# Rows of the query, key and feature stacks in order (dimension, head) in a decoder layer

### Which function is being tuned?

```python
x = x + attention(layernorm(x))          # 16 heads of 16, 512 tokens
x = x + mlstm(layernorm(x), ctx, ctx)    # 4 heads
x = x + experts(layernorm(x))            # 8 experts, hidden 1024, sigmoid gates

# in attention, for each head
q_prime = exp(xq @ proj.T - diag_q - max_m(...)) + 1e-4      # 24 random features
k_prime = exp(xk @ proj.T - diag_k - max_nm(...)) + 1e-4
g_scores = q_prime @ k_prime.T * SCALE + mask                # feature scores, window 128
l_scores = q @ k.T * SCALE + mask                            # dots, window 128
out = (softmax(l_scores - log_norm) - relu(g_scores) * g_prime_scale) @ v \
      + (q_prime @ cumsum(k_prime x v)) * g_prime_scale
```

### What was edited?

Columns of the query and key projection are permuted on the host, so that rows of the transposed blocks stand in order (dimension, head). Features stand as (group of 4 heads, feature, head in the group). A stack row of eight heads is then 4 KB in one piece in DRAM, and two of the three row blocks come with one load: four loads per half chunk, with the same bytes, in place of six. Feature stores have pieces of 1 KB in place of 512 bytes. VectorE's reductions and broadcasts over features now step over elements; the key logits become a subtraction, with a small product ahead of it. A selection mask of 128x64 drawn by GpSimd gives way to one of 128x4 that VectorE reduces from the identity.

```diff
-    f_dram = nc.dram_tensor("f_dram", [NT, 2, NHALF, 2, NG // 2, P, P], F32, kind="Internal").ap()
+    f_dram = nc.dram_tensor("f_dram", [NT, 2, NHALF, 2, P, NG // 2, P], F32, kind="Internal").ap()
...
-        kf = sb("kf", [P, NT, H, MP])
+        kf = sb("kf", [P, NT, NG, MP, HG])
...
+        def real(f, t):
+            return f[:, t, :, 0:M, :].rearrange("p g m h -> p g (m h)")
+        def by_head(flat):
+            return flat.rearrange("p (g m h) -> p g m h", m=MP, h=HG)[:, :, 0:M, :]
+        def over_m(v):
+            return v.rearrange("p (g h) -> p g h", h=HG).unsqueeze(2).to_broadcast([P, NG, M, HG])
+        def per_head(v):
+            return v.rearrange("p (g h) -> p g h", h=HG)
+        def feature_slot(h):
+            return h // HP * HP + h % HG * 2 + h % HP // HG
...
-                for j, dst, srcs in ((0, qs[:, hs, :], (0, 1, 0)), (2, ks[:, hs, c % 2, :], (0, 0, 1))):
-                    for r, s in enumerate(srcs):
-                        sp.dma_start(dst[DH * r:DH * r + DH, :, :].bitcast(F32),
-                                     qk_dram[c, s, j + half, :, :].rearrange("(h d) n -> d h n", d=DH))\
-                          .then_inc(qs_loaded[half], 16)
+                for dst, j, pair, single in ((qs[:, hs, :], half, 0, 2), (ks[:, c % 2, hs, :], 2 + half, 1, 0)):
+                    both, high = dst[DH * pair:DH * (pair + 2), :, :], dst[DH * single:DH * (single + 1), :, :]
+                    sp.dma_start(both.bitcast(F32), qk_dram[c, :, j, :, :].rearrange("s (d h) n -> s d (h n)", d=DH))\
+                      .then_inc(qs_loaded[half], 16)
+                    sp.dma_start(high.bitcast(F32), qk_dram[c, 0, j, :, :].rearrange("(d h) n -> d (h n)", d=DH))\
+                      .then_inc(qs_loaded[half], 16)
...
-                        sp.dma_start(f_dram[c, w, half, :, :, :, :].rearrange("s g p n -> p (s g) n"),
-                                     fhl[:, w, half, :, :, :].rearrange("p s g n -> p (s g) n").bitcast(F32))                          .then_inc(f_stored[half], 16)
+                        sp.dma_start(f_dram[c, w, half, :, :, :, :].rearrange("s p g n -> p s (g n)"),
+                                     fhl[:, w, half, :, :, :].rearrange("p s g n -> p s (g n)").bitcast(F32))\
+                          .then_inc(f_stored[half], 16)
...
-                for w, dst, srcs in ((0, qfs[:, hs, :], (0, 1, 0)), (1, kfs[:, hs, c % 2, :], (0, 0, 1))):
-                    for r, s in enumerate(srcs):
-                        sp.dma_start(dst[M * r:M * r + M, :, :].bitcast(F32),
-                                     f_dram[c, w, half, s, :, :, :].rearrange("g (h m) n -> m (g h) n", m=MP)[0:M, :, :])\
-                          .then_inc(fs_loaded[half], 16)
+                for w, dst, pair, single in ((0, qfs[:, hs, :], 0, 2), (1, kfs[:, c % 2, hs, :], 1, 0)):
+                    both, high = dst[M * pair:M * (pair + 2), :, :], dst[M * single:M * (single + 1), :, :]
+                    src = f_dram[c, w, half, :, :, :, :].rearrange("s (m h) g n -> s m (h g n)", m=MP)
+                    sp.dma_start(both.bitcast(F32), src[:, 0:M, :]).then_inc(fs_loaded[half], 16)
+                    sp.dma_start(high.bitcast(F32), src[0, 0:M, :]).then_inc(fs_loaded[half], 16)
...
-                nc.vector.tensor_reduce(sq[:, t, :], sqt[:, t % 2, :].rearrange("p (h d) -> p h d", d=DH),
-                                        AX.X, ALU.add).then_inc(sq_read, 1)
+                nc.vector.tensor_reduce(sq[:, t, :].rearrange("p (j h) -> p j h", h=HP),
+                                        sqt[:, t % 2, :].rearrange("p (j d h) -> p j h d", d=DH, h=HP), AX.X, ALU.add).then_inc(sq_read, 1)
...
-                nc.vector.scalar_tensor_tensor(kf[:, t, :, 0:M], sq[:, t, H:2 * H].unsqueeze(2).to_broadcast([P, H, M]),
-                                               -0.5 * SCALE, xk, ALU.mult, ALU.add).then_inc(evac_of("xdk", t), 1)
+                link(nc.vector.tensor_scalar(sq[:, t, H:2 * H], sq[:, t, H:2 * H], 0.5 * SCALE, None, ALU.mult))
+                nc.vector.tensor_tensor(kf[:, t, :, 0:M, :], xk, over_m(sq[:, t, H:2 * H]), ALU.subtract).then_inc(evac_of("xdk", t), 1)
                 wait_evac(dve, "xdk", t)
-                link(nc.vector.tensor_reduce(mk[:, t, :], kf[:, t, :, 0:M], AX.X, ALU.max))
+                link(nc.vector.tensor_reduce(per_head(mk[:, t, :]), kf[:, t, :, 0:M, :].rearrange("p g m h -> p g h m"), AX.X, ALU.max))
...
-                    pe.wait_ge(qs_loaded[u // (H // 4)], 96 * (c + 1))
+                    pe.wait_ge(qs_loaded[u // (H // 4)], 64 * (c + 1))
...
-                                           ks[:, h, :, :].rearrange("p s n -> p (s n)"),
+                                           ks[:, :, h, :],
...
-                    ins = nc.tensor.matmul(dst[:, i * 256:i * 256 + slots(c) * P], qfs[:, h, :],
-                                           kfs[:, h, 0:slots(c), :].rearrange("p s n -> p (s n)"), start=True, stop=True)
+                    ins = nc.tensor.matmul(dst[:, i * 256:i * 256 + slots(c) * P], qfs[:, feature_slot(h), :],
+                                           kfs[:, 0:slots(c), feature_slot(h), :], start=True, stop=True)
...
+    order = np.arange(3 * D)
+    order[0:2 * D] = order[0:2 * D].reshape(4, HP, DH).transpose(0, 2, 1).reshape(-1)
```

More of the change, by code:

```diff
@@ L300, in decoder_kernel @@
         bo_bc = sb("bo_bc", [P, D])
-        pdh = sb("pdh", [P, HP, MP], F32R)
-        pdl = sb("pdl", [P, HP, MP], F32R)
+        pdh = sb("pdh", [P, NG // 2, MP, HG], F32R)
+        pdl = sb("pdl", [P, NG // 2, MP, HG], F32R)
         win = sb("win", [P, 3, P])
@@ L309, in decoder_kernel @@
         ones = sb("ones", [P, HL])
-        blk = sb("blk", [P, HG * DH])
+        hsel = sb("hsel", [P, HG])
         gk = sb("gk", [P, 2 * KC, 36])
@@ L344, in decoder_kernel @@
         wraw = sb("wraw", [P, 2, PCOLS])
-        qf = wraw[:, :, :].rearrange("p i (t h m) -> p (i t) h m", t=NT // 2, h=H)
-        kf = sb("kf", [P, NT, H, MP])
+        qf = wraw[:, :, :].rearrange("p i (t g m h) -> p (i t) g m h", t=NT // 2, g=NG, m=MP)
+        kf = sb("kf", [P, NT, NG, MP, HG])
         mq = sb("mq", [P, NT, H])
@@ L366, in decoder_kernel @@
         rs = sb("rs", [P, 2, H])
-        ut = sb("ut", [P, H, M])
+        ut = sb("ut", [P, NG, M, HG])
         kvs = sb("kvs", [P, NG, HG * DH])
@@ L394, in decoder_kernel @@
         GW, PT = GP[:, 0, :, :, :, :], GP[:, 1, :, :, :, :]
-        ks, kfs = (split0[0:n, i, :, :].rearrange("p w (h s n) -> p (w h) s n", h=HP, s=2)
+        ks, kfs = (split0[0:n, i, :, :].rearrange("p w x -> p (w x)").rearrange("p (s h n) -> p s h n", s=2, h=H)
                    for i, n in ((0, QROWS), (1, FROWS)))
@@ L417, in decoder_kernel @@
                wqkv_sb[:, :, :].rearrange("p k n -> p (k n)")[:, 0:PCOLS], wraw[:, 0, :], wraw[:, 1, :]]
-        hid = kf[:, :, :, :].rearrange("p t h m -> p t (h m)")
+        hid = kf[:, :, :, :, :].rearrange("p t g m h -> p t (g m h)")
         def slots(c):
             return 1 if c == 0 else 2
+        def real(f, t):
[8 more added lines that the diff above has]
+            return h // HP * HP + h % HG * 2 + h % HP // HG
         def at(name):
@@ L560, in _ @@
             for h in range(HP):
-                sp.dma_start(pd[DH * h:DH * h + DH, h, 0:M], proj).then_inc(proj_loaded, 16)
+                sp.dma_start(pd[h:P:HP, h, 0:M], proj).then_inc(proj_loaded, 16)
             for (kern, c0) in ((igk, 0), (fgk, 32)):
@@ L662, in _ @@
             nc.gpsimd.memset(v_tm[:, :, :, DH:MP], 0.0).then_inc(qkv_cleared, 1)
-            nc.gpsimd.memset(qf[:, :, :, M:MP], 0.0).then_inc(qkv_cleared, 1)
-            nc.gpsimd.memset(kf[:, :, :, M:MP], 0.0).then_inc(qkv_cleared, 1)
+            nc.gpsimd.memset(qf[:, :, :, M:MP, :].rearrange("p t g m h -> p (t g) (m h)"), 0.0).then_inc(qkv_cleared, 1)
+            nc.gpsimd.memset(kf[:, :, :, M:MP, :].rearrange("p t g m h -> p (t g) (m h)"), 0.0).then_inc(qkv_cleared, 1)
             make(nc.gpsimd.memset(nmr[:, :].bitcast(F32), 0.0))
@@ L667, in _ @@
             make(nc.gpsimd.memset(win[:, :, :], 1.0 - SCALE))
-            make(nc.gpsimd.memset(blk[:, :], 1.0))
             make(nc.gpsimd.memset(wdT[:, :], 1.0 - SCALE))
@@ L691, in add_eps @@
                 pool.wait_ge(made, t + 1)
-                nc.gpsimd.tensor_scalar(f[:, t, :, 0:M], f[:, t, :, 0:M], FEAT_EPS, None, ALU.add).then_inc(ready, 1)
+                nc.gpsimd.tensor_scalar(real(f, t), real(f, t), FEAT_EPS, None, ALU.add).then_inc(ready, 1)
             def diagonal(name):
@@ L730, in _ @@
             squares(3)
-            bv = blk[:, :].rearrange("p (h d) -> p h d", h=HG)
-            select(bv, [[-MP, HG], [0, DH]], ALU.is_ge, 0.0, 0, 1)
-            select(bv, [[MP, HG], [0, DH]], ALU.is_ge, 0.0, MP - 1, -1)
             for i in (0, 2):
@@ L799, in features_exp @@
                 act.wait_ge(ready, t + 1)
-                nc.scalar.activation(f[:, t, :, 0:M], f[:, t, :, 0:M], ACT.Exp).then_inc(done, 1)
```

(61 more changed lines are left out.)

### What does the profiler show before the change?

The page is one execution under the profiler, slowest core; times in us unless marked ns, Lnnn a source line. Parts: engine busy times, 40 slices in busy tenths (PEclk is TensorE's granted clock), DMA queues, the critical chain, the costliest instruction groups (busy, mean ns, idle before and its releaser), DMA issues.

```text
span 390.9 us, 6460 instructions; the slowest of 8 cores (388.0 to 390.9 us)
## 1 busy us (share of the span) xinstructions
PE 355.7 (91%) x2353; PEld 303.3 (78%) x2353; DVE 227.7 (58%) x493; ACT 202.6 (52%) x451; POOL 100.2 (26%) x141
## 2 busy tenths in 40 slices
PE   6987588869889879988999999999999999999995
PEld 4476366757676657877999889989899898988985
DVE  5488845366596693687466544564644626464423
ACT  4315556256575355314834436765666656566442
POOL 8742822025264344753721000000000000000000
PEclk9998986878999999998999999999999999999999
DMA  6368998974495411221210001543140423300001
GB/s 138 77 156 179 185 141 172 126 155 104 103 181 144 120 57 54 79 85 54 56 54 3 2 0 55 151 120 107 53 151 15 137 80 107 109 1 2 1 2 54
DMA packets 48210, 34.86 MB, mean 89 GB/s; under 512 B 7721, under 2 KB 45873, under 8 KB 48178
## 3 DMA queue, kind: packets, MB, share of 16 engines
q1 hardware_dynamic: 47344, 33.39, 36.8%
q10 hardware_dynamic: 834, 1.05, 1.0%
HBM read 27.61 MB, written 6.82 MB: 88 GB/s over the span
## 4 chain that ended last, share of the span: by engine, by line
PE 70%; DVE 12%; ACT 5%; SPq 3%; POOL 3%; issue 3%; DMA 3%; POOLq 0%; DVEq 0%
PE bankA L1774 10%; PE bankB L1794 7%; PE bankB L1774 6%; PE bankC L1794 6%; PE bankC L1774 6%; PE bankE L1794 4%; PE bankD L1794 4%; PE bankC L1575 3%; PE bankB L1498 2%; SPq L533 2%; ACT E L829 2%; PE bankD L1685 2%; PE bankB L1476 2%; PE bankE L1540 2%; PE bankD L1586 1%
## 5 line engine op out<-in xcount | busy, mean ns | idle before, releaser
L1448 DVE TENSOR_TENSOR hidr<-kf,hidr 128x512 fp32r<-128x512 f32 x64 | 44.8, 700 | 86.9 <-ACT kf L1004 86.8
L756 POOL TENSOR_TENSOR E<-E,GP 128x512 f32<-128x512 f32 (+1 forms) x32 | 37.3, 1170 | 61.8 <-DVE GP L1160 61.5
L1774 PE MATMUL bankA<-qkhl,split 128*128 128x512 f32 (+1 forms) x192 | 44.0, 367 | 0.0
L1002 ACT ACTIVATE hidr<-bankA,b1p 128x512 fp32r<-128x512 f32 (+1 forms) x32 | 20.3, 635 | 37.3 <-PE bankA L1774 37.3
L1774 PEld LDWEIGHTS bankA<-qkhl,split 128*128 128x128 f32 x192 | 31.3, 189 | 4.9 <-issue 0.3
L1794 PEld LDWEIGHTS bankB<-split,hidr 128*128 128x128 f32 x240 | 32.0, 189 | 3.4 <-DVE hidr L1448 1.4
L1794 PE MATMUL bankB<-split,hidr 128*128 128x256 f32 x240 | 33.9, 282 | 0.7 <-DVE hidr L1448 0.7
L1794 PE MATMUL bankC<-split,hidr 128*128 128x256 f32 x240 | 33.9, 282 | 0.0
L974 ACT ACTIVATE GP<-bankC 128x512 f32<-128x512 f32 (+1 forms) x32 | 17.5, 546 | 26.8 <-PE bankC L1575 26.5
L1794 PEld LDWEIGHTS bankC<-split,hidr 128*128 128x128 f32 x240 | 31.0, 191 | 0.1
L1774 PE MATMUL bankB<-qkhl,split 128*128 128x256 f32 (+1 forms) x144 | 29.2, 346 | 1.1 <-DVE qkhl L1290 1.1
(11 more groups left out here) (320 smaller groups left out, 746.3 us busy)
## 6 DMA issues: line engine op xcount, KB each, us to landing
wraw<-in_w SPq DMA_DIRECT2D x16, 512.0 KB, 3.8
split<-f_dram SPq DMA_DIRECT2D x48, 96.0 KB
f_dram<-split SPq DMA_DIRECT2D x16, 256.0 KB, 4.3
qk_tm<-in_w SPq DMA_DIRECT2D x8, 512.0 KB, 3.7
wqkv_sb<-in_w SPq DMA_DIRECT2D x8, 512.0 KB, 4.3
split<-qk_dram SPq DMA_DIRECT2D x48, 64.0 KB, 3.6
qk_dram<-qkhl SPq DMA_DIRECT2D x2, 512.0 KB, 4.8
qk_dram<-qkhl_late SPq DMA_DIRECT2D x2, 512.0 KB, 6.6
```

Source lines behind the costliest of these rows:

```text
L756: nc.gpsimd.tensor_tensor(e, e, GW[:, u % 2, :, 0:slots(c), :], ALU.add).then_inc(p_ready, 1)
L1002: nc.scalar.activation(hidr[:, n % RING, 0, i * w:(i + 1) * w], bank("up", n)[:, i * w:(i + 1) * w], ACT.Relu, bias=b1p[:, e, k:k + 1])
L1448: nc.vector.tensor_tensor(hidr[:, n % RING, 1, :], hid[:, n % RING, :], hidr[:, n % RING, 0, :].bitcast(F32), ALU.subtract).then_inc(hid_s ...
L1774: ins = nc.tensor.matmul(dst[:, o:o + chunks * P], w1p[e % 2][w][:, c, k * P:(k + 1) * P], x3[s][:, c, tokens], start=m == 0, stop=m == le ...
```

### What were the times without the change?

| | before |
|---|---|
| times, 3 runs | 392.43, 393.85, 423.17 us |
| median | 393.85 us |
| the profiled execution's own time | 392.64 us |
| its span on the slowest core | 390.9 us |
| TensorE busy | 355.7 us (91%) |
| VectorE busy | 227.7 us (58%) |
| ScalarE busy | 202.6 us (52%) |
| GpSimd busy | 100.2 us (26%) |
| DMA packets | 48210, 34.86 MB; 45873 under 2 KB |
| loads of dots | 48 of 64 KB |
| loads of features | 48 of 96 KB |
| stores of features | 16 of 256 KB |

### What happened to the run time?

Change in run time: +10.0%.

The changed kernel takes 433.35 us, median of 4 runs (429.57 to 434.33), against 393.36 us before. The ratio is 1.1002 with a 95% interval of 1.0964 to 1.104: 10% slower, where 387 us was forecast. (Two slow runs are left out of the ratios, 423.17 us among the times of before and 421.86 us among those of the first experiment, in which the cores of one die show a lower granted clock than the others, 0.825 to 0.88.)

What follows compares the result with a forecast made beforehand. Stack loads were taken to bind in the first two attention chunks, about 30 to 80 us. 6.7 us won minus 0.8 us for VectorE, about 6 us off about 393 us, gave 387 us, range 381 to 393 us.

Steps and rivals of the forecast that it cites:

- 4 KB rows should roughly halve what a load occupies: Stack loads in the first two attention chunks: 4 KB rows replace mostly 512-byte pieces, about 2 us off each landing.
- the rate of the expert stage: Expert stage moved 60 GB/s at share 0.20, about 300 per full share; stack loads 148 GB/s at 99% busy.
- The term for issues and landings: Two chain waits, 30 to 80 us: issues 1.8 and 0.9 us less, landings about 2 us less each; 6.7 us.
- The term for VectorE: Key logits on the chain: a small operation ahead, about 0.2 us four times, costs 0.8 us; strided reductions unchanged at 676 ns.
- The strongest way to a slower end: VectorE's strided operations take twice as long, loads on few partitions win nothing: about 401 us; slower by over 2%: 0.06.
- the 8 us that VectorE was to lose: In the slower case, some 8 us of VectorE chain between 20 and 36 us, stepping over elements, take twice as long.

Runs made afterwards that it cites:

- the first experiment: Changed kernel with each joined load split into its two row blocks, six loads per half chunk, still 4 KB rows: 393.3 us, ratio to before 0.9994.

### Why was the prediction wrong?

**Main cause.** The joined loads were confined to a few DMA engines. The change fetches two of three row blocks with one load, whose source has an outermost dimension of two blocks of 16 or 24 rows. In a stretch of 14 us (84 to 98 us) in which the chain waited for such loads, the DMA share was 0.20, that is 3.2 of 16 engines, at 69 GB/s, and for 80% of it exactly two packets were in flight; TensorE's waits for stack loads rose from 8.2 to 37.4 us. With the same joined loads laid out as 32 or 48 rows in one dimension the kernel took 394.19 us, and with each split in two 393.3 us, against 433.35 us as changed and 393.07 to 393.36 us before. So about 39 of the 40 us hang on the outermost count, not on row length, number of loads or VectorE.

The Trainium skill's page "DMA: Bandwidth & Descriptors" (section "Why a DMA increments its semaphore by 16 and not by 1", How many engines) says that a DMA runs on the largest number of engines up to 16 that divides the slowest dimension of both its sides, which makes two for each joined load. The trace agrees with it by the two packets in flight, though it names no single engine. An estimate with that page's two engines: 16 joined loads of 192 KB and 16 of 128 KB are 5.24 MB, which at 21.6 GB/s for each busy engine, from the row of the stretch, keep two engines busy for about 121 us, most of the time from 21 to 160 us in which stacks are loaded.

**The step that failed: "4 KB rows should roughly halve what a load occupies".** It took the rate of the expert stage, 300 GB/s per full share, for the stack loads, without asking whether a joined load is spread over all engines. It failed twice. First, a joined load used few engines: its 4 KB packets did take only 0.19 us each from 84 to 98 us, but about two at a time. Second, with the loads spread out the gain was small. In the packet records around the first wait on core 0, eight packets of 512 bytes took 0.41 us before (47 to 52 us), and one of 4 KB took 0.31 us with each joined load split in two (48 to 53 us): a quarter less, not half. From 44 to 76 us that kernel moved 171 GB/s at a share of 0.91, against 146 at 0.90 before, 17% more; with the joined loads in one dimension it was 156 GB/s at 0.91. Nor does rate per share follow the size of the pieces: split loads in pieces of 512 bytes and 1 KB moved 152 GB/s at a share of only 0.57. What limits the spread-out loads stays open.

**What followed from it.** Everything queued behind was held up: two feature stores stand on the chain with 9.12 and 10.01 us, and issues of single loads that took 0.44 us at the least took over 3 us, so SyncE itself came late. TensorE was also granted less clock, a mean of 0.929 for 0.964 on the slowest core: 0.71 from 105 to 113 us, between its levels of 1.2 and 2.4 GHz, after a wait of 14 us in which it was busy for 7.67 us. It was busy 13.0 us more for the same products, and busy time times mean granted clock is nearly the same, 342.9 us before and 342.5 us after. Waits (29.2 us) and busy time (13.0) add up to 42.2 us, for 40.6 us of span.

**The term for issues and landings, 6.7 us.** A gain was there, of about half the size. From the first to the third feature store, on the mean of the eight cores, the split loads won 3.4 us on the kernel before, and the four loads in one dimension, which have the fewer issues that the term counted on, 2.7 us. Of the two waits for loads on the chain, 5.36 and 5.30 us before, 2 us each were to go; the chain's two were 4.57 and 5.33 us with split loads, and 7.35 and 7.77 us in one dimension. (Each is from that kernel's slowest core, and the second wait is for features there, for dots before.)

**The term for VectorE, 0.8 us.** It was 3.5 us, on the chain of waits from the first key logits to the folding of the key maxima (from 7.3 to 10.8 us), and again at the start of the first feature store (37.70 to 41.22 us with split loads, mean of the eight cores). Reductions over strided elements were taken as unchanged; the sums of squares went from 676 to 1117 ns and the key maxima from 554 to 834 ns. The small product was priced rightly at 0.2 us for three of the four, which took about 0.17 us, but the first took 0.97 us, for a reason that stays open. Four operations of each kind add 1.8, 1.1 and 1.5 us, 4.4 us in all, of which some was hidden. The Trainium skill's page "SBUF — State Buffer" (section "Specifications (TRN2)") says that an access that crosses to a new 16-byte line pays a penalty. The trace agrees as far as the two slower reductions go, which step by 32 and 16 bytes. The query maxima, read from PSUM with the same step of 16 bytes, stayed at 538 ns for 541.

**The strongest way to a slower end** was told as operations over strided elements twice as slow, with loads on few partitions that use the engines unevenly and win nothing: 401 us. The measured time lies 32 us beyond it. Of the 8 us that VectorE was to lose, 3.5 came. Uneven use of the engines did come, but not from few partitions: with each joined load split in two the loads go to the same 16 or 24 partitions at a time, and the loss was gone. So that rival named the effect by another cause, and far too small.

**What the change can bring.** By the mean of the eight cores 3.4 us from loads are paid back with 3.5 us through VectorE, and nothing is left: 393.3 us for 393.07, with an interval of the ratio from 0.9967 to 1.0021.

### What carries over to other kernels?

Before joining loads into one with a leading block dimension, look at the outermost count on both sides: lay the blocks out so that they merge into one long dimension of rows, or keep separate loads. A wait for DMA at a low DMA share says that the 16 engines together are not the limit. Here it was loads on few engines (0.20); with split loads in padded pieces the share was 0.57, and the issue of a piecewise load took twice as long. A rate per share did not carry over from a stage with another share, so compare share and waits before reading a rate. A layout that suits the loads may make other engines step over elements, so price each reduction by its own row, in the memory it reads.

### What did the runs show of the hardware that was not expected?

- Loads that use few engines hold back what is issued behind them: SyncE's issue of a single load grew from 0.44 to over 3 us, and feature stores, which landed in 5.9 us at most before, took up to 10.0 us.
- A reduction over steps of 16 or 32 bytes took 1.5 to 1.65 times as long from SBUF (554 to 834 ns, 676 to 1117 ns) and no slower from PSUM (541 and 538 ns).
- The issue of a feature load of 96 KB on SyncE took 0.37 us as 24 rows of 4 KB, 0.45 us as 192 pieces of 512 bytes, as before the change, and 0.76 us as 96 pieces of 1 KB with padding behind each. The number of pieces does not put them in order.
- A 4 KB packet took 0.19 us on average with 3.2 packets in flight (the changed kernel, 84 to 98 us) and 0.31 us with 12.8 in flight (each joined load split in two, 48 to 53 us), both on core 0 while stacks were loaded. The time of a packet is no price of the packet alone.
